# Decoder layer on one core: Silu on ScalarE for the first pair of batch rows, with four rewritten engine orders

## The chip, the cores and the metric

The kernel runs on one core of a Trainium2 chip. The metric is the device time of one execution in microseconds (us), lower is better. The engines are TensorE (PE in the profile; PEld is its weight load), VectorE (DVE), ScalarE (ACT), GpSimd (POOL) and SyncE (SP, which here only issues DMAs).

## What is computed

One decoder layer over x of shape (4, 256, 128), in three steps, each with a residual and a layer norm. Cut to what the change touches:

```python
def bitlinear(x, w):                      # 8-bit activations, ternary weights
    xn = x * rsqrt(mean(x*x) + eps)
    s = 127 / max(|xn|)
    return (round(xn*s)/s) @ ternary(w).T
swish = lambda x: x * sigmoid(x)
# step 1: gated recurrence, then gated MLP
x = rmsnorm(h, attn_norm_w)
i, f = bitlinear(x, w_i), sigmoid(bitlinear(x, w_f))
f = lower_bound + (1 - lower_bound) * f
i = swish(i) * (1 - f)
o = scan(o_t = f_t * o_(t-1) + i_t)
o = rmsnorm(o, g_norm_w) * swish(bitlinear(x, w_g))
h = bitlinear(o, w_o) + h
gate, y = split(bitlinear(rmsnorm(h, mlp_norm_w), w_gate), 2)     # 352 each
h = h + bitlinear(swish(gate) * y, w_down)
# step 2: cross attention to ctx (softmax), step 3: 8 experts, each
# 128 -> 512 (gelu) -> 128, two of them weighted per token by a router
```

## The kernel before

The four batch rows are two units (pairs) of two rows, that is four tiles of 128 tokens each; in the orders `:0` and `:1` behind a stage are the unit. Unit 0 goes through recurrence, MLP and attention as fast as its chain of dependences lets it, to about 70 us. Then the experts of unit 0 (items 0 to 7, one for each expert) start on TensorE; the MLP and attention of unit 1 are laid between them, and items 8 to 15 are the experts of unit 1. Of each item, `fc1:n:c` are three matmuls of 512 columns into one of two PSUM banks H, `gelu:n:c` is ScalarE's Gelu out of that bank, and `fc2:n:j` the matmuls of one tile into Y. `fc1` with the next chunk of the same bank waits for the Gelu of the one before.

Every engine works through its own list of stages, in the table `ORDER`, written out by hand; an instruction at the head of a list waits on semaphores, and everything behind it on that engine waits with it. `warm:n` are n matmuls of 384 columns on an idle tile, laid in where TensorE would otherwise stand still; they are in the list like any other work, so what stands behind them comes after them.

The names used below:

- Ternary weights: `means:p` (DVE sums |w| by line L863, or L866 and L868 for part 2; PE adds over partitions, L1306), `mean_w:p` (DVE, L874 to L888), `round:p` (ACT rounds, L662, and DVE clips, L895), `turn_w:p` (PE transposes, L1316, ACT moves). Part 0 is w_i and w_f, part 1 w_g and w_o, part 2 w_gate and w_down.
- Input of the recurrence: `in_u` (product with the norm weight), `in_peak`, `in_var` (small DVE steps ending in L969, then a root on POOL, L582), `in_q` (DVE scales and rounds, L991; PE transposes, L1344; ACT moves, L702), `in_deq`, `if` (PE products, DVE writes uf and ui, L1042 and L1044), `sigmoids` (ACT, L720, L722, L726), `swish` (DVE, L1048, L1051, L1054), `scan` (DVE, L1063).
- Gated MLP: `mlp_q`, `gate0` to `gate3`, one tile each: PE writes gate and value into two banks (L1417, L1419), ACT takes tanh of half the gate (L753), and DVE makes (tanh + 1) times gate (L1109), then that times value times a scale (L1114). Two pairs of banks serve the four tiles of a unit, so PE's gate2 waits for z of tile 0 and gate3 for z of tile 1. `zsq0` to `zsq3` are the peak on DVE (L1119) and the sum of squares on ACT (L758), `z_var` the DVE steps and POOL's root, `quant_z`, `z_q0` to `z_q3`, `down`.
- Attention: `x1`, `scores`, `softmax` (ACT's Exp, L778), `turn`, `attend`, `ln2`, `x2`.
- Expert weights split in two halves: `whigh:m:n` on ACT (L690) and `wlow:m:n` on DVE (L939), `gram`, `sum_w`, `total_w`, `root_w`, `scale_w` for their scales.

swish(v) is made here as v/2 times (1 + tanh(v/2)); the half goes into a scale.

Of the kernel before, what the change touches and what calls it, by code (L numbers as in the profile page):

```python
# [125 lines left out]
def made_by(where, n, c):  # L126
# [11 lines left out]
        g:0 in_q:1 ctx:0 warm:1 o:0 ctx:1 warm:14 turn_w:2 in_deq:1 warm:3 out_q:0 turn_small warm:1 res:0 warm:3
        if:1 vw:0 gram:0 warm:10 sum_w:0 vw:1 mlp_q:0 warm:2 gate0:0 warm:1 gate1:0 warm:5 gate2:0 warm:2 gate3:0
        gram:1 warm:20 z_q0:0 z_q1:0 z_q2:0 z_q3:0 g:1 warm:2 down:0 sum_w:1 warm:23 x1:0 warm:2 scores:0 warm:1  # L140
        turn:0 attend:0 o:1 warm:18 x2:0 warm:2 fc1:0:0 fc1:0:1 router:0 fc1:0:2 fc1:0:3 out_q:1 fc1:1:0 fc1:1:1
        res:1 fc2:0:0 fc1:1:2 turn_gates:0 fc1:1:3 fc2:0:1 fc2:0:2 bias2:0 fc2:0:3 fc1:2:0 fc1:2:1 fc2:1:0 fc2:1:1
        mlp_q:1 fc2:1:2 gate0:1 gate1:1 fc1:2:2 fc2:1:3 fc1:2:3 fc1:3:0 gate2:1 gate3:1 fc1:3:1 fc2:2:0 fc2:2:1
        fc1:3:2 fc1:3:3 fc2:2:2 fc2:2:3 fc2:3:0 z_q0:1 z_q1:1 z_q2:1 z_q3:1 fc1:4:0 fc1:4:1 down:1 fc1:4:2 fc1:4:3
        fc2:3:1 fc2:3:2 fc2:3:3 fc1:5:0 fc1:5:1 x1:1 fc1:5:2 fc1:5:3 scores:1 fc1:6:0 fc1:6:1 turn:1 attend:1
        fc1:6:2 fc2:4:0 fc2:4:1 fc1:6:3 fc1:7:0 fc2:4:2 fc2:4:3 x2:1 fc1:7:1 fc2:5:0 fc1:7:2 fc1:7:3 fc2:5:1 fc2:5:2
        fc1:8:0 fc2:5:3 fc1:8:1 router:1 fc1:8:2 fc2:6:0 fc1:8:3 fc2:6:1 fc2:6:2 fc1:9:0 fc1:9:1 fc2:6:3 fc1:9:2
        fc1:9:3 fc2:7:0 fc2:7:1 fc2:7:2 fc1:10:0 fc1:10:1 fc2:7:3 fc1:10:2 turn_gates:1 fc1:10:3 fc1:11:0 fc2:8:0
        fc2:8:1 fc2:8:2 fc2:8:3 fc1:11:1 fc1:11:2 bias2:1 fc2:9:0 fc1:11:3 fc2:9:1 fc2:9:2 fc2:9:3 fc1:12:0 fc1:12:1
        fc2:10:0 fc1:12:2 fc2:10:1 fc2:10:2 fc1:12:3 fc1:13:0 fc2:10:3 fc1:13:1 fc2:11:0 fc1:13:2 fc2:11:1 fc1:13:3  # L150
        fc2:11:2 fc2:11:3 fc1:14:0 fc1:14:1 fc2:12:0 fc2:12:1 fc2:12:2 fc1:14:2 fc2:12:3 fc1:14:3 fc1:15:0 fc2:13:0
# [3 lines left out]
        in_u:0 round:0 turn_w:0 round:1 in_u:1 in_q:0 in_deq:0 round:2 sigmoids:0 turn_w:1 g:0 ctx:0 o:0 out_var:0
        ctx:1 turn_w:2 out_q:0 turn_small in_deq:1 in_q:1 res:0 mlp_var:0 mlp_q:0 gate0:0 gate1:0 gate2:0 gate3:0
        zsq0:0 zsq1:0 zsq2:0 zsq3:0 sigmoids:1 quant_z:0 z_q0:0 z_q1:0 z_q2:0 z_q3:0 g:1 whigh:0:0 whigh:0:1
        whigh:1:0 whigh:1:1 x1:0 softmax:0 turn:0 gelu_table whigh:0:2 o:1 whigh:0:3 out_var:1 x2:0 x2_t:0 gelu:0:0
        gelu:0:1 gelu:0:2 gelu:0:3 out_q:1 router:0 gelu:1:0 gelu:1:1 res:1 turn_gates:0 mlp_var:1 gelu:1:2 gelu:1:3
        whigh:1:2 gelu:2:0 gelu:2:1 whigh:1:3 mlp_q:1 gate0:1 gate1:1 gelu:2:2 zsq0:1 gelu:2:3 gate2:1 zsq1:1  # L160
        gate3:1 gelu:3:0 gelu:3:1 zsq2:1 zsq3:1 gelu:3:2 gelu:3:3 quant_z:1 z_q0:1 z_q1:1 z_q2:1 z_q3:1 gelu:4:0
        gelu:4:1 gelu:4:2 gelu:4:3 gelu:5:0 gelu:5:1 x1:1 gelu:5:2 gelu:5:3 softmax:1 turn:1 gelu:6:0 gelu:6:1
        gelu:6:2 gelu:6:3 gelu:7:0 x2:1 gelu:7:1 gelu:7:2 x2_t:1 gelu:7:3 gelu:8:0 gelu:8:1 gelu:8:2 gelu:8:3
        gelu:9:0 gelu:9:1 high:8:0 high:8:1 router:1 gelu:9:2 gelu:9:3 high:8:2 high:8:3 gelu:10:0 gelu:10:1
        high:9:0 gelu:10:2 high:9:1 gelu:10:3 high:9:2 high:9:3 gelu:11:0 turn_gates:1 high:10:0 gelu:11:1 high:10:1
        high:10:2 high:10:3 gelu:11:2 gelu:11:3 high:11:0 gelu:12:0 high:11:1 gelu:12:1 high:11:2 high:11:3
        gelu:12:2 gelu:12:3 gelu:13:0 high:12:0 high:12:1 gelu:13:1 high:12:2 high:12:3 gelu:13:2 gelu:13:3
        high:13:0 high:13:1 high:13:2 high:13:3 gelu:14:0 gelu:14:1 gelu:14:2 high:14:0 high:14:1 high:14:2
        gelu:14:3 high:14:3 gelu:15:0 gelu:15:1 high:15:0 high:15:1 gelu:15:2 gelu:15:3 high:15:2 high:15:3""",
    "DVE": """  # L170
        means:0 in_u:0 mean_w:0 in_peak:0 in_var:0 means:1 round:0 mean_w:1 means:2 in_q:0 round:1 in_peak:1
        mean_w:2 in_deq:0 in_var:1 if:0 in_q:1 swish:0 scan:0 gain:0 o:0 round:2 out_peak:0 out_var:0 out_q:0
        key_masks res:0 mlp_peak:0 in_deq:1 mlp_var:0 if:1 gram:0 mlp_q:0 vw:0 total_w:0 vw:1 gate0:0 gate1:0
        gate2:0 gate3:0 zsq2:0 zsq0:0 zsq3:0 zsq1:0 z_var:0 z_inv:0 quant_z:0 swish:1 gram:1 scale_w:0 down:0 x1:0
        wlow:0:0 scan:1 total_w:1 scores:0 scale_w:1 wlow:0:1 gain:1 turn:0 ln2:0 o:1 x2:0 out_peak:1 out_var:1
        x2_lo:0 out_q:1 router:0 wlow:0:2 weigh:0 res:1 mlp_peak:1 mlp_var:1 bias2:0 combine:0 mlp_q:1 wlow:1:0
        wlow:1:1 gate0:1 gate1:1 zsq0:1 gate2:1 gate3:1 zsq3:1 zsq1:1 zsq2:1 scale_gates:0 z_var:1 combine:1 z_inv:1
        quant_z:1 wlow:1:2 wlow:1:3 high:4:0 down:1 x1:1 wlow:0:3 high:4:1 high:4:2 high:4:3 scores:1 low:4:3
        high:5:0 combine:2 turn:1 high:5:1 high:5:2 ln2:1 combine:3 x2:1 high:5:3 low:5:3 high:6:0 x2_lo:1 high:6:1
        high:6:2 combine:4 high:6:3 low:6:3 high:7:0 high:7:1 combine:5 high:7:2 high:7:3 router:1 low:7:3 combine:6  # L180
        weigh:1 low:8:3 scale_gates:1 combine:7 final:0 low:9:3 bias2:1 low:10:3 combine:8 combine:9 final_apply:0
        low:11:3 low:12:3 combine:10 combine:11 low:13:3 low:14:3 combine:12 combine:13 low:15:2 low:15:3 combine:14
        combine:15 final_apply:1""",
    "Pool": """
# [1432 lines left out]
```

## Time and profile before

| | us |
|---|---|
| time, median of 3 runs | 183.47 |
| lowest and highest of the 3 | 183.23, 242.76 |
| the profiled execution, its own time | 183.05 |
| its span in the profile | 181.2 |
| PE busy | 165.4 (91%) |
| DVE busy | 135.0 (75%) |
| ACT busy | 131.6 (73%) |
| POOL busy | 71.5 (39%) |

The profile follows one execution. The span runs from the first to the last instruction; the rest of the execution's own time, 1.85 us, lies around it. Busy shares are averages over very different stages, and the fillers count as PE work: a share near 90% does not say that PE sets the end everywhere. A busy time is from start to end of an instruction, and neighbours on one engine overlap by some 0.1 us, so the distance from start to start says what one more instruction costs.

### The profile page before, as it was taken

How to read it: one execution, taken by the hardware profiler on the slowest of the kernel's cores; microseconds unless marked ns; L12 is line 12 of the kernel's file. 1: busy time of each engine (PE TensorE's matmuls, PEld its weight loads, DVE VectorE, ACT ScalarE, POOL GpSimd, SP SyncE). 2: the span in 40 equal slices, each digit the busy share in tenths (PEclk: the TensorE clock that was granted, in tenths of full speed). 3: DMA queues.
4: the chain of work that ended last, by engine and by line, in shares of the span. 5: the costliest groups of instructions: out<-in, count | busy, mean ns of one | idle time of the engine just before them, and what ended most of it. 6: DMA issues, size and time to landing. Idle time of an engine off the chain costs nothing.

```text
span 181.2 us, 4052 instructions
## 1 busy us (share of the span) xinstructions
PE 165.4 (91%) x1446; PEld 118.1 (65%) x1446; DVE 135.0 (75%) x435; ACT 131.6 (73%) x310; POOL 71.5 (39%) x74
## 2 busy tenths in 40 slices
...
DMA packets 11141, 7.17 MB, mean 40 GB/s; under 512 B 906, under 2 KB 10098, under 8 KB 11122
## 3 DMA queue, kind: packets, MB, share of 16 engines
...
q8 instruction: 11, 0.18, 0.4%
...
HBM read 6.40 MB, written 0.52 MB: 38 GB/s over the span
## 4 chain that ended last, share of the span: by engine, by line
PE 58%; DVE 10%; ACT 2%; POOL 2%; issue 2%; POOLq 0%; DVEq 0%; ACTq 0%
PE Y L1561 8%; PE H L1537 8%; PE H L1532 8%; PE H L1533 8%; PE Y L1563 6%; PE Y L1565 5%; PE Y L1564 5%; PE B L1344 2%; PE A L1489 1%; POOL rstd L586 1%; DVE bn L1004 1%; PE B L1446 1%; PE A L1446 1%; DVE peak_z L1119 1%; PE A L1478 1%
## 5 line engine op out<-in xcount | busy, mean ns | idle before, releaser
L808 ACT ACTIVATE hid<-H,b_T,w_in_scale 128x512 f32<-128x512 f32 x64 | 47.3, 773 | 10.8 <-PE H L1537 10.6
L631 POOL TENSOR_TENSOR wide<-hid,h_hi 128x512 f16<-128x512 f32 x35 | 43.0, 1247 | 26.3 <-DVE h_hi L1207 14.0
L1518 PE MATMUL Y<-idle 128*128 128x384 bf16 x173 | 32.8, 332 | 0.0
L1563 PE MATMUL Y<-w_hi,h_hi 128*128 128x128 f16 x176 | 30.7, 219 | 0.0
L1564 PE MATMUL Y<-w_lo,h_hi 128*128 128x128 f16 x176 | 30.7, 219 | 0.0
L1565 PE MATMUL Y<-w_hi,wide 128*128 128x128 f16 x176 | 30.7, 219 | 0.0
L1532 PE MATMUL H<-x_hi,w_hi 128*128 128x512 f16 x64 | 24.3, 379 | 1.1 <-ACT hid L808 0.7
L1537 PE MATMUL H<-x_lo,w_hi 128*128 128x512 f16 x64 | 24.3, 379 | 0.1
L1533 PE MATMUL H<-x_hi,w_lo 128*128 128x512 f16 x64 | 24.2, 379 | 0.0
L1518 PEld LDWEIGHTS Y<-idle 128*128 128x128 bf16 x173 | 17.3, 102 | 10.3 <-issue 1.4
L816 ACT ACTIVATE h_hi<-hid 128x512 f16<-128x512 f32 x32 | 18.4, 621 | 2.4 <-PE Y L1565 2.4
L1214 DVE TENSOR_TENSOR wide<-hid,h_hi 128x512 f16<-128x512 f32 x13 | 11.8, 915 | 10.5 <-ACT h_hi L816 10.4
L1563 PEld LDWEIGHTS Y<-w_hi,h_hi 128*128 128x128 f16 x176 | 17.2, 98 | 3.1 <-issue 0.4
L1564 PEld LDWEIGHTS Y<-w_lo,h_hi 128*128 128x128 f16 x176 | 17.2, 98 | 2.6
L1565 PEld LDWEIGHTS Y<-w_hi,wide 128*128 128x128 f16 x176 | 17.2, 98 | 0.0
L1561 PEld LDWEIGHTS Y<-w_sb,hid 128*128 128x128 f32 x128 | 15.5, 192 | 1.0
L1561 PE MATMUL Y<-w_sb,hid 128*128 128x128 f32 x128 | 15.9, 276 | 0.0
L1232 DVE SCALAR_TENSOR_TENSOR acc<-Y,gate_s,acc 128x128 f32<-128x128 f32 x44 | 12.3, 342 | 2.7 <-issue 2.6
L1537 PEld LDWEIGHTS H<-x_lo,w_hi 128*128 128x128 f16 x64 | 6.3, 98 | 8.0 <-DVE x_lo L1169 0.6
L939 DVE SCALAR_TENSOR_TENSOR w_lo<-w_sb,w_up,w_hi 128x1024 f16<-128x1024 f32 x8 | 10.1, 1280 | 0.3 <-DVE w_up L925 0.3
L1532 PEld LDWEIGHTS H<-x_hi,w_hi 128*128 128x128 f16 x64 | 6.4, 100 | 5.3 <-ACT hid L808 2.0
L582 POOL TENSOR_TENSOR root_z<-var_z,half 128x4 f32<-128x4 f32 x2 | 2.0, 1012 | 18.7 <-DVE var_z L958 18.7
...
## 6 DMA issues: line engine op xcount, KB each, us to landing
...
```

Of the source, the lines that this page charges most:

```text
L631: v.tensor_tensor(h_lo[:, n % 2, c, 0:cols], hid[:, n % 2, c, 0:cols], h_hi[:, n % 2, c, 0:cols], ALU.subtract).then_inc(h_lo_pool, 1)
L808: a.activation(hid[:, n % 2, c, 0:cols], H[c % HBANKS][:, 0:cols], ACT.Gelu, scale=w_in_scale[:, g, 0, l:l + 1], bias=b1_T[:, e * CHUNKS + ...
L816: a.activation(h_hi[:, n % 2, c, 0:cols], hid[:, n % 2, c, 0:cols], ACT.Copy).then_inc(h_hi_act, 1)
L1232: v.scalar_tensor_tensor(acc[:, t, :], bank, gate[:, t, e:e + 1], acc[:, t, :], ALU.mult, ALU.add).then_inc(combined, 1)
L1518: t_.matmul(warm, idle[:, 0:P], idle[:, 0:3 * P], start=True, stop=True)
L1532: t_.matmul(bank, w_hi[0][:, e, cols], x_hi, start=True, stop=False)
L1533: t_.matmul(bank, w_lo[0][:, e, cols], x_hi, start=False, stop=False)
L1537: t_.matmul(bank, w_hi[0][:, e, cols], x_lo, start=False, stop=True).then_inc(fc1_done, 1)
L1561: last = t_.matmul(bank, hid[:, n % 2, c, cols], w_sb[1][:, e, rows], start=(c == 0), stop=(c == CHUNKS - 1))
L1563: t_.matmul(bank, h_hi[:, n % 2, c, cols], w_hi[1][:, e, rows], start=(c == 0), stop=False)
L1564: t_.matmul(bank, h_hi[:, n % 2, c, cols], w_lo[1][:, e, rows], start=False, stop=False)
L1565: last = t_.matmul(bank, h_lo[:, n % 2, c, cols], w_hi[1][:, e, rows], start=False, stop=(c == CHUNKS - 1))
```

## The change

For unit 0 only (`silu_by_table(k)` is k == 0), swish is taken from ScalarE's Silu in place of tanh and a VectorE product:

```diff
+def silu_by_table(k):
+    return k == 0
...
-                    a.activation(th_i[k][:], ui[k][:], ACT.Tanh, scale=half_mean[:, 0:1]).then_inc(thi_ready, 1)
+                    if silu_by_table(k):
+                        a.activation(th_i[k][:], ui[k][:], ACT.Silu, scale=wmean[:, 0:1]).then_inc(thi_ready, 1)
+                    else:
+                        a.activation(th_i[k][:], ui[k][:], ACT.Tanh, scale=half_mean[:, 0:1]).then_inc(thi_ready, 1)
...
-                    a.activation(omf_T[k][:], th_f[k][:], ACT.Identity, bias=omf_bias[:], scale=omf_scale[:]).then_inc(omf_ready, 1)
+                    bias, scale = (f_gain, neg_gain) if silu_by_table(k) else (omf_bias, omf_scale)
+                    a.activation(omf_T[k][:], th_f[k][:], ACT.Identity, bias=bias[:], scale=scale[:]).then_inc(omf_ready, 1)
...
+                    if silu_by_table(k):
+                        a.activation(zt[k][:, j, :], GATE_BANKS[k][j % 2][0][:, 0:INNER], ACT.Silu, scale=deqg[k][:, j:j + 1]).then_inc(zt_ready, 1)
...
+            act.wait_ge(consts_ready, 1)
+            a.activation(silu_idle[:], ones[:, 0:1], ACT.Silu)
...
-                    v.scalar_tensor_tensor(th_i[k][:], th_i[k][:], 1.0, ui[k][:], ALU.add, ALU.mult).then_inc(si_ready, 1)
+                    if not silu_by_table(k):
+                        v.scalar_tensor_tensor(th_i[k][:], th_i[k][:], 1.0, ui[k][:], ALU.add, ALU.mult).then_inc(si_ready, 1)
...
+                    if silu_by_table(k):
+                        dve.wait_ge(deqh_ready, k + 1)
+                        dve.wait_ge(value_done, n + 1)
+                        v.scalar_tensor_tensor(z[k][:, j, :], GATE_BANKS[k][j % 2][1][:, 0:INNER], deqg[k][:, j:j + 1], zt[k][:, j, :],
+                                               ALU.mult, ALU.mult).then_inc(z_ready, 1)
+                        return
```

So in each gate of unit 0 two VectorE operations become one, the small steps deqh and deqgg of unit 0 go, one product of 128x512 goes from `swish:0`, and one small operation (neg_gain, 128x1) comes in. A Silu on a tile of one element stands first on ScalarE, and ScalarE's first table load moves there. The compiler puts one more table load before the Exp of unit 0's softmax: the set with Silu, which also serves tanh, has no Exp.

All four orders are new. One line of PE's:

```diff
-        warm:13 means:0 warm:14 means:1 turn_w:0 warm:13 means:2 warm:5 in_q:0 in_deq:0 turn_w:1 warm:1 if:0 warm:17
+        warm:13 means:0 warm:11 means:1 turn_w:0 warm:17 means:2 warm:5 in_q:0 in_deq:0 turn_w:1 warm:1 if:0 warm:13
```

Other moves: ScalarE and DVE do `round` for part 2 ahead of moving the input's transposes; `sigmoids:1` and `g:1` come before `quant_z:0`; `gain:1`, `o:1`, `out_q:1` and `res:1` of unit 1 come before `x2:0`, while two of the eight `whigh` go from before `x2:0` to among unit 0's experts; before `attend:1` PE does `fc2:4:0`.

The start of VectorE's list before the change, from the first peak of the input (peak_in) to the first scaled input (q_d, unit 0); wabs and wmean are the ternary means:

```order
L944 TENSOR_REDUCE peak_in<-u 128x4
L953 TENSOR_SCALAR peakq_in<-peak_in 128x4
L962 TENSOR_SCALAR tail_in<-ssx_in 128x4
L969 SCALAR_TENSOR_TENSOR var_in<-ssu_in,tail_in 128x4
L863 TENSOR_REDUCE wabs<-wraw 128x2
L895 TENSOR_SCALAR wraw<-wraw 128x128 x2
L874 TENSOR_SCALAR wmean<-Y 128x2
L879 RECIPROCAL wscale<-wmean 128x2
L866 TENSOR_REDUCE wabs<-wraw 128x1
L868 TENSOR_REDUCE wabs<-wraw 128x1
L977 SCALAR_TENSOR_TENSOR step_in<-root_in,peakq_in 128x4
```

The same place after it:

```order
L967 TENSOR_REDUCE peak_in<-u 128x4
L885 TENSOR_REDUCE wabs<-wraw 128x2
L918 TENSOR_SCALAR wraw<-wraw 128x128 x2
...
L992 SCALAR_TENSOR_TENSOR var_in<-ssu_in,tail_in 128x4
L888 TENSOR_REDUCE wabs<-wraw 128x1
L890 TENSOR_REDUCE wabs<-wraw 128x1
L898 TENSOR_SCALAR wmean<-Y 128x1
L899 TENSOR_SCALAR wmean<-Y 128x1
L901 RECIPROCAL wscale<-wmean 128x2
L1000 SCALAR_TENSOR_TENSOR step_in<-root_in,peakq_in 128x4
```

The variance (var_in) moved behind the means of part 1, and the scales of part 2 (wmean of one column, which wait for PE's sum) moved in front of the step that leads to q_d.

VectorE's list in the four gates of unit 0 before the change; wide is zt, za or z by turns, A, B and H are the banks with gate and value:

```order
L1109 SCALAR_TENSOR_TENSOR wide<-wide,A 128x352
L1114 SCALAR_TENSOR_TENSOR wide<-B,deqgg,wide 128x352
L1109 SCALAR_TENSOR_TENSOR wide<-wide,H 128x352
L1114 SCALAR_TENSOR_TENSOR wide<-H,deqgg,wide 128x352
L1109 SCALAR_TENSOR_TENSOR wide<-wide,A 128x352
L1114 SCALAR_TENSOR_TENSOR wide<-B,deqgg,wide 128x352
L1109 SCALAR_TENSOR_TENSOR wide<-wide,H 128x352
L1114 SCALAR_TENSOR_TENSOR wide<-H,deqgg,wide 128x352
L1119 TENSOR_REDUCE peak_z<-wide 128x1 x4
L953 TENSOR_SCALAR peakq_z<-peak_z 128x4
```

And after it:

```order
L1140 SCALAR_TENSOR_TENSOR wide<-B,deqg,wide 128x352
L1140 SCALAR_TENSOR_TENSOR wide<-H,deqg,wide 128x352
L1153 TENSOR_REDUCE peak_z<-wide 128x1 x2
L1140 SCALAR_TENSOR_TENSOR wide<-B,deqg,wide 128x352
L1140 SCALAR_TENSOR_TENSOR wide<-H,deqg,wide 128x352
L1153 TENSOR_REDUCE peak_z<-wide 128x1 x2
L976 TENSOR_SCALAR peakq_z<-peak_z 128x4
```

Four products went, and two of the four peaks moved in between the products.

## Rows read from the trace of the kernel before

**Rows 1.** The page: busy time, share of the span and instructions of TensorE.

```profile
PE 165.4 (91%) x1446; PEld 118.1 (65%) x1446; DVE 135.0 (75%) x435; ACT 131.6 (73%) x310; POOL 71.5 (39%) x74
```

**Rows 2.** Busy time by stretch: from:to, length, engines, PE's granted clock, DMA, GB/s.

```profile
80.00:90.00 10.00, 10.00 (x74) 8.13 (x74) 8.34 (x25) 8.81 (x19) 2.24 (x2) 1.00 0.00 0
```

**Rows 3.** TensorE in order of time, 70 us on: start, us, [idle before <-releaser].

```profile
70.13 0.38 PE L1532 MATMUL H<-x_hi,w_hi 128*128 128x512 f16 x1 [0.45 <-ACT x_hi L787]
...
73.81 0.60 PE L1344 MATMUL B<-ident,q_d 128*128 128x128 f32 x4
...
115.18 0.39 PE L1532 MATMUL H<-x_hi,w_hi 128*128 128x512 f16 x1 [0.68 <-ACT hid L808]
```

**Rows 4.** The chain that ended last, in order of time: start, us, what.

```profile
44.58 1.72 DVE peak_z L1119 x4
46.64 1.02 POOL root_z L582
...
67.85 1.12 DVE xt L1014 x4
```

**Rows 5.** VectorE in order of time, the gates of unit 0.

```profile
40.03 0.52 DVE L1109 SCALAR_TENSOR_TENSOR wide<-wide,A 128x352 f32<-128x352 f32 x1 [0.70 <-ACT wide L753]
40.66 0.58 DVE L1114 SCALAR_TENSOR_TENSOR wide<-B,deqgg,wide 128x352 f32<-128x352 f32 x1
...
44.50 1.79 DVE L1119 TENSOR_REDUCE peak_z<-wide 128x1 f32<-128x352 f32 x4
...
46.40 0.16 DVE L958 TENSOR_SCALAR var_z<-ssu_z 128x4 f32<-128x4 f32 x1
```

**Rows 6.** ScalarE in order of time, the same gates.

```profile
39.45 0.55 ACT L753 ACTIVATE wide<-A,deqh 128x352 f32<-128x352 f32 x1 [0.48 <-PE A L1417]
...
43.22 0.49 ACT L758 ACTIVATE wide<-wide 128x352 f32<-128x352 f32 x1
```

**Rows 7.** TensorE in order of time, the start of the kernel.

```profile
10.36 2.28 PE L1518 MATMUL Y<-idle 128*128 128x384 bf16 x13
12.47 0.28 PE L1306 MATMUL Y<-wabs,ones 128*128 128x2 f32 x2
```

**Rows 8.** VectorE in order of time, the start of the kernel.

```profile
8.96 0.17 DVE L953 TENSOR_SCALAR peakq_in<-peak_in 128x4 f32<-128x4 f32 x1
...
9.40 0.41 DVE L863 TENSOR_REDUCE wabs<-wraw 128x2 f32<-128x256 f32 x1
...
11.84 0.15 DVE L977 SCALAR_TENSOR_TENSOR step_in<-root_in,peakq_in 128x4 f32<-128x4 f32 x1
...
12.24 0.88 DVE L991 TENSOR_SCALAR q_d<-u,inv_in 128x128 f32<-128x128 f32 x4
...
16.18 0.69 DVE L1042 TENSOR_TENSOR wide<-B,deq_bc 128x512 f32<-128x512 f32 x1 [0.96 <-PE B L1372]
...
18.65 0.69 DVE L1048 SCALAR_TENSOR_TENSOR wide<-wide 128x512 f32<-128x512 f32 x1
...
20.49 1.27 DVE L1063 TENSOR_TENSOR_SCAN deq_bc<-wide 128x256 f32<-128x256 f32 x2
```

**Rows 9.** ScalarE in order of time, the start of the kernel.

```profile
15.45 1.59 ACT L662 ACTIVATE wraw<-wraw,round_up,wscale 128x768 f32<-128x768 f32 x2
18.16 0.80 ACT L726 ACTIVATE wide<-wide,omf_bias,omf_scale 128x512 f32<-128x512 f32 x1
```

**Rows 10.** ScalarE in order of time: weight halves, both softmaxes, the second with its table load.

```profile
51.85 4.27 ACT L690 ACTIVATE w_hi<-w_sb,w_up 128x1024 f16<-128x1024 f32 x4
...
59.86 0.47 ACT L778 ACTIVATE prob<-A,negmax 128x256 f32<-128x256 f32 x1 [2.08 <-DVE negmax L1150]
...
108.69 1.28 ACT L778 ACT_TABLE_LOAD   x1
```

**Rows 11.** VectorE in order of time, the first minimum of unit 1's scores.

```profile
108.86 0.69 DVE L1150 TENSOR_REDUCE negmax<-A 128x2 f32<-128x512 f32 x1 [0.94 <-PE A L1446]
```

More of the change, by code:

```diff
@@ L65, in product_on_pool, with tanh_units @@
     return k >= 1
+def silu_by_table(k):
+    return k == 0
+def tanh_units(k):
+    return sum(not silu_by_table(m) for m in range(k + 1))
 def pool_products(k):
@@ L136 @@
     "PE": """
-        warm:13 means:0 warm:14 means:1 turn_w:0 warm:13 means:2 warm:5 in_q:0 in_deq:0 turn_w:1 warm:1 if:0 warm:17
[L138 to L151, printed above, removed]
@@ L152 @@
-        fc2:13:1 fc1:15:1 fc2:13:2 fc2:13:3 fc1:15:2 fc1:15:3 fc2:14:0 fc2:14:1 fc2:14:2 fc2:14:3 fc2:15:0 fc2:15:1
-        fc2:15:2 fc2:15:3""",
-    "ACT": """
[L155 to L169, printed above, removed]
@@ L170 @@
-    "DVE": """
[L171 to L183, printed above, removed]
@@ new lines @@
+        warm:13 means:0 warm:11 means:1 turn_w:0 warm:17 means:2 warm:5 in_q:0 in_deq:0 turn_w:1 warm:1 if:0 warm:13
+        in_q:1 g:0 warm:6 o:0 ctx:0 in_deq:1 warm:1 ctx:1 turn_w:2 warm:7 out_q:0 warm:2 res:0 if:1 turn_small
+        warm:1 vw:0 gram:0 vw:1 g:1 warm:9 mlp_q:0 sum_w:0 warm:2 gate0:0 gate1:0 warm:3 gate2:0 gate3:0 gram:1
+        warm:14 z_q0:0 z_q1:0 z_q2:0 z_q3:0 warm:4 down:0 o:1 warm:21 x1:0 warm:2 scores:0 sum_w:1 warm:1 turn:0
+        attend:0 out_q:1 warm:2 res:1 warm:11 x2:0 warm:2 fc1:0:0 fc1:0:1 warm:1 fc1:0:2 fc1:0:3 router:0 fc1:1:0
@@ new lines @@
+        fc1:1:1 fc2:0:0 fc2:0:1 fc1:1:2 fc1:1:3 fc2:0:2 fc2:0:3 turn_gates:0 fc1:2:0 fc2:1:0 mlp_q:1 bias2:0 gate0:1
+        fc1:2:1 fc1:2:2 gate1:1 fc2:1:1 gate2:1 fc1:2:3 fc2:1:2 fc1:3:0 gate3:1 fc1:3:1 fc2:1:3 fc2:2:0 fc2:2:1
+        fc1:3:2 fc1:3:3 fc2:2:2 z_q0:1 z_q1:1 z_q2:1 z_q3:1 fc2:2:3 fc2:3:0 down:1 fc1:4:0 fc2:3:1 fc1:4:1 fc2:3:2
+        fc1:4:2 fc1:4:3 fc2:3:3 x1:1 fc1:5:0 fc1:5:1 scores:1 fc1:5:2 fc1:5:3 turn:1 fc2:4:0 attend:1 fc1:6:0
+        fc1:6:1 fc2:4:1 fc2:4:2 fc1:6:2 fc1:6:3 fc2:4:3 x2:1 fc1:7:0 fc1:7:1 fc2:5:0 fc1:7:2 fc2:5:1 fc2:5:2 fc1:7:3
```

55 lines of the change are left out of this document (49 added, 6 removed).

## The prediction

> **What bounds the kernel now.** I read the page first. TensorE is busy for 91% of the span [rows 1], but the page's share counts the fillers, so I split the span into stretches. In the stretches of 10 us from 80 to 160, seven of the eight show TensorE busy without a break, and all eight full clock; the first stands in [rows 2]. There TensorE's own work sets the pace. The list of TensorE in order of time says where this begins: the first expert matmul starts at 70.13, and behind it only one wait stands out, 0.68 us at 115.18, for a Gelu behind a table load [rows 3]. So the kernel has two parts. From 70.13 on, time is the sum of TensorE's work plus its few waits. Before 70.13, the chain of waits runs from engine to engine through unit 0: peaks on VectorE, a root on GpSimd, the quantised product, the two layer norms up to x2 [rows 4]. The first part is paid in latency, and whatever shortens the chain brings all of the second part forward. Work of VectorE in the first part is worth its time only where the chain runs through it, and the gates are such a place: (tanh + 1) times gate, then times value, four times with little between them [rows 5].
>
> **The gates of unit 0.** Before, the first tanh starts at 39.45 [rows 6] and the step behind the peaks (var_z) at 46.40 [rows 5], 6.95 us later. After the first product's start at 40.03, the eight products take until 44.50, 4.47 us or 1.12 a tile; the four peaks then 1.79, 0.45 each. After the change VectorE needs, from the first Silu: 0.58 until it can start (40.03 less 39.45), four products like that of L1114 at about 0.50 from start to start (0.58 long, less the overlap), four peaks at 0.45, 0.08 for the small step, and about 0.1 because the third Silu stands behind a sum of squares, 0.48 a piece [rows 6], that now comes between. That is 0.58 + 2.00 + 1.80 + 0.18 = 4.56 us, a gain of 2.4. ScalarE's four sums of squares end with it, since two of them lie between the gates. The peaks moved in between cost nothing extra: before, VectorE's products hid no wait either. TensorE's banks are free in time, as it waits for z of tile 0 as before and that comes no later. What is late next is the root on GpSimd, 1.02 us, unchanged. I find nothing after it that would hold the chain: the unit-1 work moved in front of x2 (gain, o, out_q, res) lies in the waits for the roots and for TensorE. The closest is the minimum of the scores, for which VectorE comes free only some 0.05 us ahead.
>
> **The start of the kernel.** Here the new order costs. The fillers go at 2.11/13 = 0.162 us each (10.36 to 12.47) [rows 7]. VectorE now does the variance behind the means of part 1, so the weights' first transposes end about 0.45 us earlier and the fillers start at 9.90. But there are 17 instead of 13: 9.90 + 17 x 0.162 = 12.66 for the sum of part 2, against 12.47. In the old order nothing urgent waited for that sum; q_d started at 12.24, 0.40 behind its first step [rows 8]. Now the three scales of part 2 stand in front of that step. They can start when the sum is out, 12.66 + 0.28 + 0.06 = 13.0, and need 0.35, so q_d starts at 13.0 + 0.35 + 0.40 = 13.75, 1.5 us later. Part comes back. Before, q_d to uf took 3.94 us, of which TensorE's five fillers held up the transposes by some 0.3, and I count 3.45: uf at about 17.2 instead of 16.18, +1.0. The rounding of part 2, 1.49 us with its overlap [rows 9], used to stand between the input's scales and tanh; now it ends just as the transposes do, and costs nothing. Then tanh, Silu and the third activation follow each other: tanh starts when uf is written (17.2 + 0.7 = 17.9), the first two take 0.61 each with their overlap (16.94 to 18.16 before), the third 0.80, and all end at about 19.95. Before, they ended at 18.96 [rows 9], but VectorE only then finished other work, and did three products (0.60, 0.45, 0.79 from 18.65 to 20.49 [rows 8]). Now two are left, 1.24: the scan starts at 20.0 + 1.24 = 21.25 instead of 20.49, +0.8. So the product saved here only makes +1.0 into +0.8. From the scan to the quantised MLP input the same engines do the same things in nearly the same order; I carry +0.8 through to the first gate (40.25).
>
> **The second part.** Start of the experts: 70.13 + 0.8 - 2.4 = 68.5. Of TensorE's work behind that, out_q:1 and res:1 now come before it: four transposes (0.44; in [rows 3] they are 0.60 with the overlap) and four short matmuls (0.22), less one new filler (0.16): -0.5. The wait at 115.18 should go, because fc2:4:0 now lies under the table loads: -0.7. Against it, ScalarE is fuller in the first 20 us: two more weight halves of 4.27/4 = 1.07 each [rows 10], and sums of squares of unit 1 between the first Gelus. TensorE's list and ScalarE's list up to unit 1's z come out nearly level, 24.4 and 23.7 us, so I put 0.6 us of new waits there. Together -0.6 for work and waits.
>
> **Prices that the trace does not show.** Silu itself is nowhere in it. The nearest activation, tanh of the same tile, takes 0.55 [rows 6]; between activations of 128x512 in this kernel the spread is small, so I bound each Silu on the path at 0.1 less to 0.1 more, two on the path, and take 0. The extra table load before unit 0's Exp lasts 1.28, as the one at 108.69 does [rows 10]. That one began before the minimum it is in front of (108.86, [rows 11]), so a load does not wait for the operand of the Exp behind it. Unit 0's Exp stood idle for 2.08 us before it started [rows 10], and in the new order the move of x1 stands just before the load as it did before the Exp: hidden, 0.8 left. Its bounds are -0.1 (nothing at all, and the next load finds the engine idle) and +1.28 (not hidden); I take 0, since [rows 11] is the same thing. All of unit 0's tanh and Silu run from the first load, as only one more load is in the compiled list.
>
> The Trainium skill (ScalarE: Activation LUTs, What ACT_TABLE_LOAD costs) would charge a switch about 2.66 us, because it counts a drain of 1.38 beside the 1.28. The row at 108.69 shows no such thing in front of or behind the load. By that rule the Exp would be late by 2.66 - 2.08 = 0.6 us, an estimate from the page's figure, and the sum would be 181.4.
>
> **Sum.** Against the profiled execution: 183.05 + 0.8 - 2.4 - 0.5 - 0.7 + 0.6 = 180.85. That execution is 0.42 below the median of the runs shown (183.47), and 0.18 below their lowest; I say 181.0, which is 1.3% less than the median.
>
> **Rivals.**
> 1. *The start costs nothing.* If the w_gate and w_down sums were not the last thing in (or TensorE reached them sooner than my count of fillers), the +0.8 goes and the time is 180.2; with the waits of the expert stretch gone too (-0.6), 179.6, faster by over 2%. For it: on VectorE alone, the part-2 scales are 0.35 us of work. Against: the 17 fillers stand in the list ahead of the sum, and TensorE does them one by one. A chance of 0.2.
> 2. *ScalarE bounds the first experts: slower.* From 68.5 to about 93 ScalarE has 23.7 us of work in TensorE's 24.4. If it falls behind once, each fc1 waits for its Gelu and each weight half between two Gelus is paid in full: four of 1.07, 4.3 us in place of my 0.6. Then the time is 180.85 - 0.6 + 4.3 = 184.5. For it: ScalarE is busy for 8.81 of 10 us from 80 to 90 already [rows 2]. Against: before the change TensorE waited nearly nowhere in this stretch with two halves in it. It decides from the point where new waits between 68.5 and 93 pass 2.8 us (2.2 of gain and my 0.6). A chance of 0.08.
> 3. *The new order eats the gates' gain within unit 0.* The unit-1 work before x2 gets in front of a layer norm or the scores once for 0.5 to 1.5 us: 181.4 to 182.4, still within 2%. For it: the margin of 0.05 us at the minimum of the scores. A chance of 0.22.
> 4. *Silu isn't served from the first set*: each change between tanh and Silu is a load of 1.28, at the recurrence's input two of them on the path: 180.85 + 2.6 = 183.4. The compiled list speaks against it, 0.02.
>
> **Numbers.** My forecast, 180 to 181.8, holds 0.48. A measurement of this kernel can tell about 2% from no change, 3.7 us: faster means under 179.8. Faster 0.2: half of rival 1, and 0.1 for a gain in my forecast's own terms that is larger than I count. Slower (over 187.1) 0.02: the far end of rival 2. Within 2% 0.78. The range of 8 in 10 takes in rival 1 and most of rival 3, with the bounds of Silu and of the table load: 179.3 to 183.0.
>
> **What would show it.** In the new profile: one VectorE product a gate, the first Silu to var_z in 4.4 to 4.8 us; means of part 2 on TensorE at about 12.7 behind 17 fillers, q_d at about 13.7, scan at about 21.2; the first expert matmul at 68 to 69; the new load before the first Exp, and the Exp not behind it but behind the minimum; the wait at the second pair of table loads gone; new short waits of fc1 for Gelu between 70 and 93. I am wrong if the first expert matmul starts before 67.5 or after 69.5, if TensorE waits over 2 us between 70 and 93, or if the Exp starts right at the end of its load.

## The result, and the profile after the change

The changed kernel takes 181.81 us, median of 4 runs (181.63 to 182.17). The kernel before, run beside it on the same chip, takes 183.35. The ratio is 0.9922, 95% interval [0.9899, 0.9945]: a gain of 0.8%, and well within the 2% that the prediction took as what can be told from no change. One of the four runs of the kernel before took 242.76 us and the ratio leaves it out, which is why it is not quite 181.81/183.35. The forecast was 181.0, a gain of 1.3%; the median lies 0.01 us above the upper end of its narrow band (180 to 181.8) and inside its range (179.3 to 183.0).

The profiled execution took 181.7 us with a span of 179.9, against 183.05 and 181.2 before. The page says first that nothing large moved: TensorE's busy share is again 91%, with 24 instructions fewer than in [rows 1].

```profile
PE 162.9 (91%) x1422; PEld 116.2 (65%) x1422; DVE 132.0 (73%) x429; ACT 133.2 (74%) x312; POOL 71.3 (40%) x74
```

So I read the trace by landmarks, in the order of the prediction's steps. First VectorE at the start of the kernel (start, us, engine, line, operation, and in brackets the idle time before with its releaser), the answer to [rows 8]:

```profile
9.13 1.42 DVE L918 TENSOR_SCALAR wraw<-wraw 128x128 f32<-128x128 f32 x2
...
13.85 0.16 DVE L898 TENSOR_SCALAR wmean<-Y 128x1 f32<-128x1 f32 x1 [1.33 <-PE Y L1340]
...
14.59 0.88 DVE L1014 TENSOR_SCALAR q_d<-u,inv_in 128x128 f32<-128x128 f32 x4
...
18.00 0.69 DVE L1065 TENSOR_TENSOR wide<-B,deq_bc 128x512 f32<-128x512 f32 x1
...
21.34 0.68 DVE L1079 TENSOR_TENSOR wide<-wide 128x512 f32<-128x512 f32 x1
22.12 0.69 DVE L1088 TENSOR_TENSOR_SCAN deq_bc<-wide 128x256 f32<-128x256 f32 x1
```

The scales of part 2 wait 1.33 us for TensorE's sum, as the prediction said they would. But everything is some 0.9 us later than it said: q_d starts at 14.59 where 13.75 was expected, the scan at 22.12 where 21.25 was. TensorE's list shows where that comes in, the answer to [rows 7]:

```profile
9.52 0.31 PE L1350 MATMUL H<-ident,wraw 128*128 128x128 f32 x1
10.61 0.33 PE L1350 MATMUL H<-ident,wraw 128*128 128x128 f32 x1 [0.79 <-DVE wraw L918]
10.78 2.93 PE L1552 MATMUL Y<-idle 128*128 128x384 bf16 x17
13.54 0.28 PE L1340 MATMUL Y<-wabs,ones 128*128 128x2 f32 x2
```

The 17 fillers start at 10.78 and not at 9.90, because the second transpose of part 0 waited for the second clip. The same clip from VectorE's side, in a stretch that leaves out the first clip, and GpSimd beside it:

```profile
9.27 1.29 DVE L918 TENSOR_SCALAR wraw<-wraw 128x128 f32<-128x128 f32 x1
```

```profile
9.10 1.37 POOL L605 TENSOR_TENSOR u<-xt,norm_w 128x512 f32<-128x512 f32 x1
11.31 1.04 POOL L594 TENSOR_TENSOR root_in<-var_in,half 128x4 f32<-128x4 f32 x1 [0.84 <-DVE var_in L992]
```

The second clip of a 128x128 tile took 1.29 us; it ends at 10.56, just behind GpSimd's input product of unit 1 at 10.47. The first clip, at 9.13, took its usual 0.22 us although the product's row begins 0.03 earlier. GpSimd's new order does that product ahead of the root, so it now meets the clips.

The gates of unit 0, VectorE and then ScalarE, the answers to [rows 5] and [rows 6]:

```profile
41.34 0.58 DVE L1140 SCALAR_TENSOR_TENSOR wide<-B,deqg,wide 128x352 f32<-128x352 f32 x1 [0.22 <-ACT wide L770]
41.84 0.57 DVE L1140 SCALAR_TENSOR_TENSOR wide<-H,deqg,wide 128x352 f32<-128x352 f32 x1
42.34 0.93 DVE L1153 TENSOR_REDUCE peak_z<-wide 128x1 f32<-128x352 f32 x2
43.19 0.57 DVE L1140 SCALAR_TENSOR_TENSOR wide<-B,deqg,wide 128x352 f32<-128x352 f32 x1
43.68 0.58 DVE L1140 SCALAR_TENSOR_TENSOR wide<-H,deqg,wide 128x352 f32<-128x352 f32 x1
44.17 0.94 DVE L1153 TENSOR_REDUCE peak_z<-wide 128x1 f32<-128x352 f32 x2
45.14 0.17 DVE L976 TENSOR_SCALAR peakq_z<-peak_z 128x4 f32<-128x4 f32 x1
45.22 0.17 DVE L981 TENSOR_SCALAR var_z<-ssu_z 128x4 f32<-128x4 f32 x1
```

```profile
40.76 0.55 ACT L770 ACTIVATE wide<-A,deqg 128x352 f32<-128x352 f32 x1 [0.47 <-PE A L1451]
41.21 0.55 ACT L770 ACTIVATE wide<-H,deqg 128x352 f32<-128x352 f32 x1
```

VectorE works from 41.34 to var_z without a wait; from the first Silu to var_z it is 4.46 us (4.56 predicted, 6.95 before). Silu takes 0.55 on this tile, what tanh took [rows 6]. The first gate itself is 1.31 later than before.

ScalarE around unit 0's softmax, the answer to [rows 10]:

```profile
56.00 0.60 ACT L792 ACTIVATE x_T<-B 128x512 f32<-128x512 f32 x1 [0.75 <-PE B L1378]
56.61 1.28 ACT L797 ACT_TABLE_LOAD   x1
58.73 0.47 ACT L797 ACTIVATE prob<-A,negmax 128x256 f32<-128x256 f32 x1 [0.84 <-DVE negmax L1184]
...
63.85 0.60 ACT L714 ACTIVATE qT_d<-B 128x512 bf16<-128x512 f32 x1 [0.90 <-PE B L1378]
64.46 1.28 ACT L842 ACT_TABLE_LOAD   x1
65.76 0.20 ACT L842 ACTIVATE gelu_idle<-ones 128x1 f32<-128x1 f32 x1
```

The new load ends at 57.89, and the Exp stands idle 0.84 us more for its minimum: hidden. The move of x_T ends 0.01 ahead of this load. The load at 64.46 has an operation close on both sides: the one ahead ends 0.01 before it, the one behind starts 0.02 after its end.

Then the experts. TensorE in order of time, the answer to [rows 3]:

```profile
68.95 0.38 PE L1566 MATMUL H<-x_hi,w_hi 128*128 128x512 f16 x1 [0.45 <-ACT x_hi L806]
...
112.36 0.38 PE L1566 MATMUL H<-x_hi,w_hi 128*128 128x512 f16 x1 [0.32 <-ACT hid L827]
...
117.80 0.66 PE L1378 MATMUL B<-ident,xt 128*128 128x128 f32 x4 [0.67 <-DVE xt L1037]
...
170.78 0.22 PE L1599 MATMUL Y<-w_hi,wide 128*128 128x128 f16 x1
171.59 0.22 PE L1597 MATMUL A<-w_hi,h_hi 128*128 128x128 f16 x1 [0.60 <-DVE wide L1248]
```

And the busy time of that whole stretch, from the first expert matmul to the last expert product ahead of the final wait (from:to, length, then the engines), of the kernel before and of the changed one:

```profile
70.13:172.23 102.10, 101.24 (x976) 76.05 (x976) 75.60 (x223) 83.95 (x154) 51.56 (x43) 1.00 0.02 4
```

```profile
68.95:170.78 101.83, 100.72 (x969) 75.74 (x969) 73.24 (x215) 85.31 (x155) 50.41 (x42) 1.00 0.02 4
```

TensorE's work fell by 0.52 us (0.5 predicted), but its idle time rose from 0.86 to 1.11. The wait for a Gelu behind unit 1's table loads fell from 0.68 to 0.32 and did not go, and a new wait of 0.67 stands at x2:1. The granted clock was 1.00 in both.

The sum in one line: the profiled executions differ by 183.05 - 181.7 = 1.35 us. Of it: +1.31 at the first gate, -2.49 in the gates, 0.0 from var_z to the first expert matmul (23.73 before and after), -0.27 in the experts, +0.15 from the last expert product ahead of the final wait to the end of the span, and -0.05 outside the span.

### The profile page after: what moved, and what is told of

Same layout as the page of the kernel before. It is cut to its first block and busy times, and to the rows that moved or that the text cites. A ratio compares the mean times of both kernels' runs of the same rounds, so it can differ in the third digit from the quotient of the medians.

```text
span 179.9 us, 4000 instructions
## 1 busy us (share of the span) xinstructions
PE 162.9 (91%) x1422; PEld 116.2 (65%) x1422; DVE 132.0 (73%) x429; ACT 133.2 (74%) x312; POOL 71.3 (40%) x74
## 5 line engine op out<-in xcount | busy, mean ns | idle before, releaser
L1552 PE MATMUL Y<-idle 128*128 128x384 bf16 x149 | 29.1, 335 | 0.0
L1552 PEld LDWEIGHTS Y<-idle 128*128 128x128 bf16 x149 | 15.2, 104 | 8.9 <-issue 1.7
L1248 DVE TENSOR_TENSOR wide<-hid,h_hi 128x512 f16<-128x512 f32 x13 | 10.8, 836 | 13.1 <-ACT h_hi L835 13.0
L598 POOL TENSOR_TENSOR rstd<-lnv,minus_half 128x4 f32<-128x4 f32 x4 | 4.0, 1008 | 13.5 <-DVE lnv L1032 13.5
```

Of the source, the lines that this page charges most:

```text
L1552: t_.matmul(warm, idle[:, 0:P], idle[:, 0:3 * P], start=True, stop=True)
```

## The experiments

The moment at which the first ternary means (wmean) reach VectorE comes from the loads and lay anywhere from 7.0 to 8.0 us (7.30 before, 7.20 after the change) in these profiles. So the start is compared from that step: "scan" and "first gate" in the table are the times from it to the scan's start and to the first tanh or Silu of the gates. "Gates" is from there to var_z, "experts" the stretch of the two rows above. All kernels compute the whole layer. Ratios are against the kernel before, run beside each.

| kernel | us, median | ratio [95%] | scan | first gate | gates | experts |
|---|---|---|---|---|---|---|
| before | 183.35 | 1 | 13.19 | 32.15 | 6.95 | 102.10 |
| changed | 181.81 | 0.9922 [0.9899, 0.9945] | 14.92 | 33.56 | 4.46 | 101.83 |
| e1_root_first | 181.47 | 0.9898 [0.9881, 0.9915] | 14.22 | 32.86 | 4.46 | 101.84 |
| e2_old_start | 180.78 | 0.9864 [0.9849, 0.9879] | 13.48 | 32.54 | 4.47 | 101.83 |
| e3_silu_old_orders | 181.81 | 0.9921 [0.9906, 0.9937] | 13.48 | 32.43 | 5.21 | 102.09 |
| e4_tanh_new_orders | 183.79 | 1.0029 [1.0014, 1.0044] | 14.96 | 33.61 | 6.94 | 101.83 |
| e5_x2_later | 181.53 | 0.9908 [0.9888, 0.9929] | 14.65 | 33.30 | 4.46 | 101.40 |
| e6_tanh_at_input | 181.36 | 0.9893 [0.9872, 0.9914] | 13.66 | 32.72 | 4.46 | 101.83 |
| e7_fillers_13 | 181.21 | 0.9893 [0.9872, 0.9914] | 14.21 | 32.85 | 4.46 | 101.83 |
| e8_old_start_x2_later | 180.63 | 0.9863 [0.9839, 0.9886] | 13.50 | 32.57 | 4.46 | 101.42 |
| e9_before_one_more | 183.88 | 1.0026 [1.0014, 1.0039] | 13.60 | 32.55 | 6.95 | 102.09 |
| e10_two_more | 180.27 | 0.9834 [0.9816, 0.9853] | 13.08 | 32.14 | 4.46 | 101.40 |
| e11_memset_on_gpsimd | 183.35 | 1.0006 [0.9989, 1.0024] | 13.19 | 32.14 | 6.95 | 102.08 |
| e12_memset_behind_scan | 183.34 | 1.0004 [0.9991, 1.0017] | 13.20 | 32.18 | 6.95 | 102.09 |

### e1_root_first: GpSimd's root ahead of its product

The changed kernel with one move in GpSimd's list, back to the old place:

```diff
-        in_u:1 in_var:0 in_var:1 gain:0 out_var:0 mlp_var:0 root_w:0 swish:1 z_var:0 gain:1 down:0 out_var:1
+        in_var:0 in_u:1 in_var:1 gain:0 out_var:0 mlp_var:0 root_w:0 swish:1 z_var:0 gain:1 down:0 out_var:1
```

> Changed kernel with one thing back: GpSimd does the root of unit 0's variance ahead of unit 1's input product, as before the change. Theory: the second clip of part 0, 1.29 us long in the changed kernel, was held up by that product on GpSimd; without it the clip takes about 0.2, the scan starts about 0.85 us earlier (21.25), the first expert matmul too, and the time falls by 0.8 to about 181.0. Rival: the clip is long for another reason (the data of ScalarE's rounding late); then it stays at 1.3 us and the time at 181.8.

The clips are short again, 0.35 for the pair, in VectorE's order of time:

```profile
9.41 0.41 DVE L885 TENSOR_REDUCE wabs<-wraw 128x2 f32<-128x256 f32 x1
9.74 0.35 DVE L918 TENSOR_SCALAR wraw<-wraw 128x128 f32<-128x128 f32 x2
```

So the product was what held the clip. Two more traces have the product in its new place, e5 and e4, and there it holds the first clip: 9.46 to 10.44 beside a product that ends at 10.35, and 9.41 to 10.49 beside one that ends at 10.40. In all three the held clip ends 0.09 us after the product. The product waits for its own load and not for wmean, so the price moves with the loads: e5 has the start of the changed kernel, wmean comes 0.33 later against the same product, and its scan is 0.27 nearer to wmean.

Counted from wmean, q_d comes 1.01 us earlier in e1 than in the changed kernel (6.38 for 7.39), but the scan only 0.70, and the reason stands in ScalarE's order of time:

```profile
13.54 0.31 ACT L709 ACTIVATE junk<-u 128x128 bf16<-128x128 f32 x1 [0.53 <-POOL u L605]
...
14.73 1.59 ACT L674 ACTIVATE wraw<-wraw,round_up,wscale 128x768 f32<-128x768 f32 x2
16.22 0.58 ACT L714 ACTIVATE qT_d<-A 128x512 bf16<-128x512 f32 x1
```

Unit 1's product is now late (it starts at 12.24), ScalarE's sums of squares wait for it, and the rounding of part 2 and the move of the input's transposes stand behind them. In time the gain was some 0.3 to 0.4 us, where 0.8 was expected, and the two intervals overlap: the block is shown by the clip's own duration, its price by the trace.

### e2_old_start: the old order up to the scan

The old order of means, rounding and input in all four lists up to the scan, and the rest as changed. VectorE's part:

```diff
-        in_u:0 means:0 mean_w:0 in_peak:0 means:1 round:0 mean_w:1 in_var:0 means:2 mean_w:2 in_q:0 round:1
+        in_u:0 means:0 mean_w:0 in_peak:0 in_var:0 means:1 round:0 mean_w:1 means:2 in_q:0 round:1 in_peak:1
...
-        in_peak:1 round:2 in_deq:0 in_var:1 if:0 in_q:1 swish:0 scan:0 gain:0 o:0 out_peak:0 in_deq:1 out_var:0
+        mean_w:2 in_deq:0 in_var:1 if:0 in_q:1 swish:0 scan:0 gain:0 o:0 round:2 out_peak:0 in_deq:1 out_var:0
```

> Changed kernel with the old order of all four engines up to the scan of unit 0 (Silu stays, the part-2 scales come after the input's q_d again, 14 and 13 fillers). Theory: the new start costs 0.85 by the clip and 0.8 by the scales of part 2; the scan starts at about 20.2 instead of 22.1, the first gate about 1.3 to 1.6 us earlier, the time is about 180.1. Rival: the start's loss is taken up later on VectorE anyhow (the gram in front of the MLP's scales); then it is no lower than 181.2.

The first gate comes 1.02 us earlier than in the changed kernel and the median is 1.0 lower: the new order of the start costs 1.0 us net, and this kernel is faster than the changed one (the two intervals do not meet). The 180.1 expected was not reached, for two reasons that the trace shows. One is a gap that the kernel before does not have, between the last product and the scan on VectorE:

```profile
19.59 0.68 DVE L1079 TENSOR_TENSOR wide<-wide 128x512 f32<-128x512 f32 x1
20.78 1.27 DVE L1088 TENSOR_TENSOR_SCAN deq_bc<-wide 128x256 f32<-128x256 f32 x2 [0.51 <-DVE wide L1079]
```

From start to start it is 1.19 us; in the changed kernel it is 22.12 - 21.34 = 0.78. e9 to e12 follow that up. The other is behind the scan, and what the rival named in part: the scan comes 1.44 us earlier than in the changed kernel, the first gate 1.02. The clips of part 2 stand in their old place again, between the norm product u and its peak, where VectorE goes from u to the peak in 1.32 us and not in 0.72; from the scan to var_out it is 5.96 for 5.54. e6, e8 and e10 have the same list there, and no run puts it right.

### e3_silu_old_orders and e4_tanh_new_orders: the two halves of the change

e3 is the changed code with the table of orders of the kernel before. e4 is the changed kernel with tanh and its products again, in the new orders:

```diff
 def silu_by_table(k):
-    return k == 0
+    return k < 0
...
-            act.wait_ge(consts_ready, 1)
-            a.activation(silu_idle[:], ones[:, 0:1], ACT.Silu)
...
-                    dve.wait_ge(za_ready, n + 1 - TILE0[1])
+                    dve.wait_ge(za_ready, n + 1)
```

> Silu alone: the changed code with the old orders of all engines. Theory: the gain is that of the gates and does not need the new orders; first Silu to var_z 5.3 us (6.95 before), 0.2 at the recurrence's input, the new table load hidden: about 181.5, at or under the changed kernel. Rival: the new orders are what turns the saved products into time (the peaks between the gates, unit-1 work ahead of x2); then Silu alone stays within 0.5 us of the kernel before, 183 or more.

> The new orders alone: tanh and VectorE's products everywhere again (as the kernel before computes), the new orders kept. Theory: four more products in the gates at 0.55 to 0.6 and one at the recurrence's input, partly hidden (0.3): about 184.4, slower than the kernel before, since the new start costs 1.3 to 1.6 us. Rival: the new orders are neutral or a gain by themselves (less work of TensorE behind x2): then at most 183.4.

e3 takes the same 181.81 us as the changed kernel, 181.5 was expected: four new lists together bring nothing. Their parts are there, and nearly cancel: the start costs 33.56 - 32.43 = 1.13 (e3 has the gap of e2 ahead of its scan, which the changed kernel is spared), the peaks between the products bring 5.21 - 4.46 = 0.75, the experts 0.26. Why the old order of the gates is slower with Silu shows on VectorE in e3:

```profile
40.99 0.57 DVE L1140 SCALAR_TENSOR_TENSOR wide<-H,deqg,wide 128x352 f32<-128x352 f32 x1
42.08 0.58 DVE L1140 SCALAR_TENSOR_TENSOR wide<-B,deqg,wide 128x352 f32<-128x352 f32 x1 [0.51 <-ACT wide L770]
42.70 0.59 DVE L1140 SCALAR_TENSOR_TENSOR wide<-H,deqg,wide 128x352 f32<-128x352 f32 x1
43.21 1.79 DVE L1153 TENSOR_REDUCE peak_z<-wide 128x1 f32<-128x352 f32 x4
```

With one product a tile VectorE runs ahead, and stands 0.51 us for the third Silu, which waits for TensorE's third gate; in the new order two peaks fill that time. e4 is 1.98 us slower than the changed kernel by the medians, 0.3% slower than the kernel before; its gates take 6.94, and the way from var_z to the experts and their stretch are as in the changed kernel. So Silu, nearly all of it in the gates, is the whole gain, and the orders without it are a small loss. The moved peaks pay only together with Silu: 0.75 with it, 0.01 with tanh. The 184.4 expected of e4 was 0.6 too high.

### e5_x2_later and e8_old_start_x2_later: the wait at x2:1

e5 is the changed kernel with one step of expert 7 between expert 6 and x2:1, on TensorE and ScalarE; e8 is the same in e2.

```diff
-        fc1:6:1 fc2:4:1 fc2:4:2 fc1:6:2 fc1:6:3 fc2:4:3 x2:1 fc1:7:0 fc1:7:1 ...
+        fc1:6:1 fc2:4:1 fc2:4:2 fc1:6:2 fc1:6:3 fc2:4:3 fc1:7:0 x2:1 fc1:7:1 ...
...
-        gelu:6:2 gelu:6:3 x2:1 gelu:7:0 x2_t:1 gelu:7:1 ...
+        gelu:6:2 gelu:6:3 gelu:7:0 x2:1 gelu:7:1 x2_t:1 ...
```

> Changed kernel with the transposes of x2:1 one step later: TensorE does fc1:7:0 first and ScalarE gelu:7:0 first. Theory: TensorE's new wait of 0.83 us at 116.9 (for the layer norm's product on VectorE) is part of why the expert stretch gave back only 0.3 us; it shrinks to 0.1 to 0.2 and the time falls by 0.6 to 0.7, to about 181.1. Rival: the wait only moves (the next fc2 waits for its operand, or the end waits longer): unchanged at 181.8.

> The old start and the later x2:1 together. Theory: the two are apart in time and add up: 180.8 less 0.65 = 180.1. Rival: they do not add up, 180.8.

The wait of 0.67 is gone, in TensorE's order of time of e5:

```profile
117.46 0.38 PE L1571 MATMUL H<-x_lo,w_hi 128*128 128x512 f16 x1
117.87 0.66 PE L1378 MATMUL B<-ident,xt 128*128 128x128 f32 x4
```

and the stretch of the experts is 0.43 shorter (101.83 to 101.40), where 0.65 was expected; two short waits of about 0.2 stand in its place. In the medians it is 0.28 in e5 and 0.15 in e8, both within the intervals, and neither came to the time that was expected (181.1 and 180.1). So the wait's 0.4 is seen in the trace and not resolved in the times.

### e6_tanh_at_input and e7_fillers_13: two terms of the start

e6 is e2 with tanh and the VectorE product at the recurrence's input. e7 is e1 with 13 fillers ahead of the sum of part 2:

```diff
-                    if silu_by_table(k):
-                        a.activation(th_i[k][:], ui[k][:], ACT.Silu, scale=wmean[:, 0:1]).then_inc(thi_ready, 1)
-                    else:
-                        a.activation(th_i[k][:], ui[k][:], ACT.Tanh, scale=half_mean[:, 0:1]).then_inc(thi_ready, 1)
+                    a.activation(th_i[k][:], ui[k][:], ACT.Tanh, scale=half_mean[:, 0:1]).then_inc(thi_ready, 1)
```

```diff
-        warm:13 means:0 warm:11 means:1 turn_w:0 warm:17 means:2 warm:5 in_q:0 in_deq:0 turn_w:1 warm:1 if:0 warm:13
+        warm:13 means:0 warm:11 means:1 turn_w:0 warm:13 means:2 warm:5 in_q:0 in_deq:0 turn_w:1 warm:1 if:0 warm:13
```

> The kernel with the old start (180.8), but with tanh and VectorE's product at the recurrence's input; Silu only in the gates. Theory: the product lies almost wholly in VectorE's wait for ScalarE's third activation, so it costs 0.2 us or nothing: 180.8 to 181.0. Rival: it costs its full 0.6 us: 181.4.

> The kernel with GpSimd's root first (181.47), and 13 fillers in place of 17 ahead of the sum of part 2. Theory: the fillers hold up the sum, which VectorE waits for in front of q_d; 4 x 0.162 = 0.65 us less there, q_d 0.65 earlier, the time 0.4 to 0.65 lower, about 181.0. Rival: ScalarE's rounding of part 2 is the next to bind in front of the input's move, and nothing is gained.

The product saved at the input is worth 0.18 us at the scan (13.66 against 13.48), with the old start. With the new start it is about 0.3: e4 has its scan at 14.96 and e5 at 14.65, with wmean within 0.06 us of each other. The median of e6, 181.36, lies where the rival put it: the medians of e6 and e2 differ by 0.6, from two jobs on two chips, and the intervals of the ratios overlap. The trace accounts for 0.18 and no more, so the times leave the price of the product open. In e7, q_d comes 0.41 earlier and the scan does not (14.21 against 14.22): with the sum of part 2 no longer late, ScalarE's list binds, as e1 showed and as the rival said. In that start, with GpSimd's root first, the four extra fillers cost nothing.

### e9 to e12: the gap ahead of the scan

e9 is the kernel before with one more VectorE operation at the start, on a tile that nothing reads. e10 is e8 with two of them. e11 has the same operation on GpSimd, e12 on VectorE directly behind the scan, both in the kernel before.

```diff
             step.mark(v.memset(round_up[:], ROUND))
+            step.mark(v.memset(spare[:], 0.0))
```

> The kernel before with one more instruction on VectorE, a memset of 128x1 to a spare tile in the idle time at its start. In the kernels with the old start and Silu, the scan starts 0.5 us after the product it waits for; in the kernel before 0.1 us. They have one instruction more ahead of it (neg_gain), or the same number and other waits. Theory: the gap comes with the scan's place in VectorE's stream of instructions; it appears here too, 0.4 us, and the time is 0.2 to 0.4 us over the kernel before. Rival: the gap comes from something in the changed code; then the scan follows within 0.1 us and the time is the same.

> The fastest kernel so far (old start, x2:1 later; 180.6) with two more memsets of 128x1 on VectorE in the idle time at its start. Theory (place in the stream): the gap of 0.5 us before the scan goes or falls in a wait, the scan starts 0.4 us earlier, and the time falls to about 180.3. Rival: the gap stays where it is, the time at 180.6.

> The kernel before with the same spare memset of 128x1, but on GpSimd instead of VectorE. If the gap of 0.52 us ahead of the first scan comes from where the scan stands in VectorE's own list of instructions, it does not appear: scan starts 0.79 us behind the start of i_T, as in the kernel before (19.70 to 20.49), and the time is that of the kernel before within 0.15 us. If the gap comes from anything that one more small operation or one more tile in memory changes (addresses, the clock of the start), it appears as with the memset on VectorE: 1.20 us from i_T to the scan, time +0.4 to +0.6 us.

> The kernel before with the spare memset of 128x1 on VectorE, but directly behind the first unit's two scans, so that all instructions ahead of the scan stand where they stood. If the gap depends on the scan's place in VectorE's list, it stays away (i_T to scan 0.79 us); the time is the kernel before plus at most 0.1 us for the memset, unless a later instruction now meets such a gap. If it depends on VectorE having one instruction more anywhere, the gap appears (1.20 us) and the time is +0.4 to +0.6 us.

VectorE in e9, then e10, then e11:

```profile
20.40 0.69 DVE L1056 TENSOR_TENSOR wide<-wide 128x512 f32<-128x512 f32 x1
21.60 1.27 DVE L1065 TENSOR_TENSOR_SCAN deq_bc<-wide 128x256 f32<-128x256 f32 x2 [0.52 <-DVE wide L1056]
```

```profile
20.21 0.69 DVE L1083 TENSOR_TENSOR wide<-wide 128x512 f32<-128x512 f32 x1
21.00 1.27 DVE L1092 TENSOR_TENSOR_SCAN deq_bc<-wide 128x256 f32<-128x256 f32 x2
```

```profile
19.96 0.69 DVE L1056 TENSOR_TENSOR wide<-wide 128x512 f32<-128x512 f32 x1
20.75 1.27 DVE L1065 TENSOR_TENSOR_SCAN deq_bc<-wide 128x256 f32<-128x256 f32 x2
```

One memset of 0.06 us ahead of the scan on VectorE makes the kernel before 0.3% slower, by a gap of 0.4 us more from start to start (1.20 in place of 0.79); the same memset on GpSimd, or behind the scan, does nothing. And where the gap is there, two more memsets take it away: e10 has its scan 0.42 us nearer to wmean than e8 and the lowest median of this study, 180.27. Its interval lies below that of the changed kernel and overlaps that of e8, so against e8 the 0.4 is seen in the traces and not resolved in the times.

What is shown is that operations ahead of the scan in VectorE's own list bring the gap and take it away. How many there are does not decide it alone: 54 stand ahead of the scan in the kernel before, in e11 and in e12, all without the gap, and 54 in e2, e3 and e8, all with it; 55 in e6 and e9, with it; 56 in the changed kernel, e1, e5, e7 and e10, and 57 in e4, without it. The kernels with 54 differ in their waits too. The cause is open. The rows of the scan and of the product ahead of it are alike in all of these kernels. The transfers do not single it out either: a transfer of one of the two queues that the profile calls instruction queues (q8 and q14) starts 0.3 us before the scan in the kernel before, which has no gap, and from 0.6 before it (e3) to 0.7 behind it (e9) in kernels that have one.

## Why the prediction was right, and where not

- **What bounds the kernel: right.** The 1.31 us at the start and the 2.49 in the gates went through unit 0 unchanged: the first expert matmul came 1.18 earlier, and from var_z to it the time is the same, 23.73.
- **The gates: right.** 4.46 from the first Silu to var_z for 4.56. The trace of e3 adds what I had only in passing: the moved peaks are worth 0.75 of the 2.49.
- **The start: a term too small.** I said +0.8 at the scan and at the first gate; it was +1.63 and +1.31. Two steps missed. The large one is "the fillers start at 9.90": I moved the variance on VectorE and did not follow what else moved, that GpSimd's product now lay over the clips. The row says 1.29 us for a clip of which two take 0.35 in e1, where the product starts later. The Trainium skill (SBUF — State Buffer, SBUF: two separate sides) has the rule: VectorE, in a mode with two ports or with two inputs in SBUF, and GpSimd share a port pair as an exclusive lock, and whichever starts first keeps it for the whole instruction. The traces agree for the held clip, which ended 0.09 us after a product that had started 0.17 before it, and in the same way in e5 and e4. The first clip in the changed kernel, 0.03 behind the start of the product's row, was not held; the product took 1.37 us there for 1.26 in e5, as if it had waited for that clip. Which ports the clips used no run shows. Not every VectorE operation is held: in the gates of unit 0 a product out of a PSUM bank at 43.19 takes 0.57 as ever, while a GpSimd product runs from 42.19 to 43.47. Without that block my term holds nearly: e1's first gate is 0.71 later than before where I said 0.8, and its q_d, 6.38 us after wmean, is at my 13.75 - 7.30 = 6.45. What bound then was not what I named, though: e7 shows that it was ScalarE's list as much as the scales of part 2. The small step is the carrying of +0.8 to the first gate. Up to the quantised MLP input it holds, +1.60 there for +1.63 at the scan; but TensorE's new list has other products no longer ahead of that input's transposes, which start 0.34 us behind q_d and not 0.95, and the first gate gets 0.29 of the loss back. One part was luck: the changed kernel is spared the gap ahead of the scan that e2 and e3 have, 0.4 us.
- **TensorE's work: right,** -0.52 for -0.5.
- **TensorE's waits: wrong in their places and in sum.** I said -0.7 and +0.6, so -0.1; idle time rose by 0.25. The wait at the second pair of table loads did not go; it fell to 0.32. Of the 0.6 put down to a fuller ScalarE almost nothing came: before 112 TensorE shows no wait worth a row. And a wait that I had not named, 0.67 at x2:1, took their place: in the old list fc1:7:0 stood ahead of x2:1, in the new one behind it. e5 puts it back ahead and the wait goes.
- **The table load: hidden, as said.** 0.84 us was left of the idle time, where I had written 0.8. The load itself takes 1.28. The 2.66 us for a switch that the Trainium skill (ScalarE: Activation LUTs, What ACT_TABLE_LOAD costs) gives is not borne out in this kernel: at 64.46 the operation ahead ends 0.01 before the load and the one behind starts 0.02 after it.
- **Silu costs what tanh costs: right,** 0.55 for both.
- **The product saved at the recurrence's input: little, as said.** I put it at 0.2 us (+1.0 into +0.8); it is 0.18 by e6's trace with the old start and about 0.3 with the new one.
- **The rivals.** The start cost more, not nothing. ScalarE did not bound the first experts: TensorE was busy for 10.00 of the 10 us from 80 to 90, with ScalarE at 9.02. Unit 1's work before x2 ate nothing: the time lies in the span of that rival, 181.4 to 182.4, but for another cause. All of unit 0's tanh and Silu ran from the first load, as the next one, at 56.61, is that of the Exp.

Together the start was 0.5 worse than forecast, the waits 0.35, and the tail behind the last wait 0.15, and the other terms 0.15 better, for a gain of 1.35 in the profiled execution where 2.2 was worked out.
